# A decoder stack on eight cores: the inverse norms of the heads by one power operation on GpSimd, in place of eight steps on VectorE

## The chip, the cores and the metric

The kernel runs on the 8 cores of one Trainium2 chip, two cores for each of the four rows of the batch, with no exchange between the cores. The time is that of the slowest core, in microseconds of device time.

## What is computed

`x` is (4, 512, 128). A front does causal attention over the row and a cross attention to 77 context rows. Then comes a stack of six layers, which holds the change. In each layer, for 16 heads of 64:

```python
def l2norm(t):
    return t / jnp.maximum(jnp.linalg.norm(t, axis=-1, keepdims=True), 1e-12)
...
for i in range(DEPTH):            # DEPTH = 6
    x = attn_layer(shift_tokens(x), Wqkv[i], q_scale[i], k_scale[i], Wo[i]) + x
    x = ffn_layer(shift_tokens(x), ln_g[i], ln_b[i], W1[i], b1[i], W2[i], b2[i]) + x
...
# attn_layer: q, k, v = split(x @ Wqkv); q, k = l2norm(q) * qs, l2norm(k) * ksc; rotary; local attention in windows of 32; @ Wo
# ffn_layer: LayerNorm, @ W1, a * gelu(gate), @ W2
```

Every token needs 32 inverse norms in each layer: one for each of 16 heads of q and of k.

## The kernel before

A core holds 384 tokens as three tiles of 128 (`WTILES = 3`), so there are 18 tiles in six layers; `t` numbers them, and a tile of 128 tokens lies on the 128 partitions. The work of a tile is cut further in two halves `h` of eight heads and two kinds, q (0) and k (1). So one "half" is 128x512.

A half of q or k goes this way. TensorE projects it into PSUM (`project`, lines 895 to 897). ScalarE squares it (`squares`, L1147). VectorE multiplies it by the cosine table (`cos_part`, L1398, writes `qk_c`) and by the sine table (`sin_part`, L1405, writes `qk_s`), and sums the squares of each head (`square_sum`, L1411, writes `ssq`). When all four halves of a tile are summed, VectorE makes the 32 inverse square roots of each token in eight small steps (`root(t, n)`, n from 0 to 7, lines 153 to 166 of the helper `root_steps`: a clamp and scale, an integer shot at the root, and six multiplies of a polynomial) into `nrm`. GpSimd adds the two rotary parts (`rotate`, L1305) and multiplies by `nrm` (`normalise`, L1311). TensorE then transposes (`transpose_qk`, L905), ScalarE copies to SBUF (L1163, L1169), TensorE makes the scores (L935), VectorE takes their maximum and subtracts it (`score_max` L1441, `score_sub` L1447), ScalarE does the exponential (L1174), VectorE the sum (`prob_sum`, L1453) and its inverse (L1458), and GpSimd scales (`normalise_prob`, L1316).

The feed-forward part has an inverse root of its own per token (`ffn_root`, the same eight helper lines on 128x1 tiles named `f_w`, `f_u`, `f_c`, `f_rstd`), then `ffn_norm` (L1490, L1492, writes `f_n`), and further on `ffn_product` (L1499, writes `f_h`). `low_x` (L1389) makes the low part of the next tile's input, for which the projections wait.

The order of each engine is written out by hand: `body(step)` of each engine lists every operation of a layer, with the feed-forward part of the layer before it woven in, and each engine runs its list strictly in order. Semaphores connect the lists. On VectorE, `root(t, n)` and `ffn_root(t, n)` stand between larger operations, so that a small step need not wait for the one just ahead of it.

Three places of a layer come up below. "The first tile" is where `root(t, n)` of the layer's first tile lies among the feed-forward steps of the layer before; "the second tile" and "the third tile" are `root(t + 1, n)` and `root(t + 2, n)`.

Of the kernel before, what the change touches and what calls it, by code (L numbers as in the profile page):

```python
# [7 lines left out]
ALU = mybir.AluOpType  # L8
# [165 lines left out]
def decoder(nc, a, out):  # L174
    with ExitStack() as ctx:
        def sb(name, shape, dt=F32):
# [20 lines left out]
            qk_s=sb("qk_s", [P, 2, INNER]),  # L197
        )
# [71 lines left out]
def front(nc, part, ctx, a, k):  # L270
# [109 lines left out]
    def pool_program(pool):  # L380
        pool.memset(idle[:, 0:512], 0.0).then_inc(s_idle, 1)
        for x_part in (k["x_high"], k["x_low"]):

            pool.memset(x_part[:, 0:1].bitcast(F32), 0.0).then_inc(k["s_shift_zero"], 1)
        pool.memset(vx[:, :, :], 0.0).then_inc(s_ones, 1)
        pool.wait_ge(s_ones, 1)
        pool.memset(vx[:, 0, XF:XF + 1], 1.0).then_inc(s_ones, 1)

        pool.wait_ge(s_only, 16)
        pool.wait_ge(s_scl, 32)  # L390
        for layer in range(DEPTH):
# [330 lines left out]
def stack(nc, part, a, k, out):  # L722
# [17 lines left out]
    def sem(name):  # L740
        return part.enter_context(nc.semaphore(name))
# [10 lines left out]
    root_w = sb("root_w", [P, 2, 2 * HH])  # L752
    root_u = sb("root_u", [P, 2, 2 * HH])
    root_c = sb("root_c", [P, 2, 2 * HH])
# [25 lines left out]
    root_done, roots_ready = sem("root_steps"), sem("roots_ready")  # L780
# [73 lines left out]
    def tensor_program(pe, front_program):  # L854
# [12 lines left out]
        def transpose_x(t):  # L867
# [4 lines left out]
            if t == 0:  # L872
                pe.wait_ge(k["s_shift_zero"], 2)
# [422 lines left out]
    def pool_program(pool):  # L1296
# [15 lines left out]

        def normalise_prob(t, h):
# [4 lines left out]
        def body(step):  # L1318
# [16 lines left out]
            if on(step):  # L1335
                t = WTILES * step
                rotate(t, 0, 1)
                normalise(t, 0, 0)
# [6 lines left out]
                rotate(t + 1, 1, 0)  # L1345
                normalise(t + 1, 0, 1)
# [8 lines left out]
                rotate(t + 2, 1, 1)  # L1355
                normalise(t + 2, 1, 1)
# [17 lines left out]
    def vector_program(dve, front_program):  # L1374
# [41 lines left out]

        def root(t, n):

            if n == 0:
                for h in range(2):  # L1420
                    for kind in range(2):
                        dve.wait_ge(summed[kind][h], t + 1)
                need(dve, roots_ready, t)
            else:
                dve.wait_ge(root_done, (ROOT_STEPS - 1) * t + root_input(n))
            if n == 1:
                for h in range(2):
                    for kind in range(2):
                        need(dve, normed[kind][h], t - 1)
            ins = root_steps(dve, n, flat(ssq[:, :, :]), 1e-24, ALU.max, flat(root_w[:, :, :]), flat(root_u[:, :, :]),  # L1430
                             flat(root_c[:, :, :]), flat(nrm[:, t % 2, :, :]))
            ins.then_inc(roots_ready if n == ROOT_STEPS - 1 else root_done, 1)
# [80 lines left out]
        def body(step):  # L1513
# [3 lines left out]
            if on(step - 1):  # L1517
                t = WTILES * (step - 1)
                root(t, 3)
# [3 lines left out]
            if on(step - 1):  # L1523
                t = WTILES * (step - 1)
                root(t, 4)
# [3 lines left out]
            if on(step - 1):  # L1529
                t = WTILES * (step - 1)  # L1530
                root(t, 5)
# [9 lines left out]
            if on(step - 1):  # L1541
                t = WTILES * (step - 1)
                root(t, 6)
# [3 lines left out]
            if on(step - 1):  # L1547
                t = WTILES * (step - 1)
                root(t, 7)
# [20 lines left out]
            if on(step - 1):  # L1570
# [4 lines left out]
                root(t + 1, 0)  # L1575
                low_x(t + 2)
                root(t + 1, 1)
                score_max(t, 0)
                root(t + 1, 2)
                score_sub(t, 0)  # L1580
                root(t + 1, 3)
                sin_part(t + 1, 1, 0)
                root(t + 1, 4)
                root(t + 1, 5)
                cos_part(t + 1, 1, 1)
                root(t + 1, 6)
                root(t + 1, 7)
# [15 lines left out]
                root(t + 2, 0)  # L1603
                cos_part(t + 2, 1, 1)
                root(t + 2, 1)
                root(t + 2, 2)
                sin_part(t + 2, 1, 1)
                root(t + 2, 3)
                root(t + 2, 4)
                root(t + 2, 5)  # L1610
                root(t + 2, 6)
                score_max(t + 1, 0)
                root(t + 2, 7)
# [67 lines left out]
            if on(step):  # L1681
                t = WTILES * step
                root(t, 0)
# [9 lines left out]
            if on(step):  # L1693
                t = WTILES * step
                root(t, 1)
# [9 lines left out]
            if on(step):  # L1705
                t = WTILES * step
                root(t, 2)
# [94 lines left out]
```

## Time and profile before

| | |
|---|---|
| time, median of 3 runs | 447.34 us (447.19 to 447.48) |
| span of the profiled execution (core 6, the slowest) | 446.6 us |
| spans of the eight cores | 442.5 to 446.6 us |
| mean granted TensorE clock of the cores | 0.962 to 0.973 |
| VectorE busy | 372.7 us, 83% |
| TensorE busy | 364.0 us, 81% |
| GpSimd busy | 268.5 us, 60% |
| ScalarE busy | 268.0 us, 60% |

The profiled execution is one run of the same program. Its span, 446.6 us, and the median of the runs, 447.34 us, are 0.7 us apart: a difference of two kernels' spans can be set against a difference of their times. The front takes the first 75 us or so; the stack's layers then follow one another with the same pattern. An engine's busy share is a mean over the span, so what it is worth to free an engine must be read from the stretch where the work lies.

### The profile page before, as it was taken

Reading aid. Unit: us, or ns where it says so; the run is one execution under the profiler, and the core shown is the slowest. Engines: PE = TensorE matmul, PEld = TensorE weight load, DVE = VectorE, ACT = ScalarE, POOL = GpSimd, SP = SyncE. Lnnn points to the kernel's source line nnn. Section 1 sums busy time; section 2 is a strip of 40 time slices with the busy share of each in tenths; the row PEclk is TensorE's granted clock in tenths of the full one; section 3 lists DMA queues with packets and bytes.
Section 4 is the critical chain, followed back from the end, with each engine's and each line's share of the span. In section 5 each row is a group of like instructions: output and inputs, shape, how many; then the busy total and the mean of one; then the engine's idle time right before and its main releaser. Section 6 shows DMA issues by size and latency. Waiting matters only on the chain.

```text
span 446.6 us, 13673 instructions; the slowest of 8 cores (442.5 to 446.6 us)
## 1 busy us (share of the span) xinstructions
PE 364.0 (81%) x5292; PEld 290.6 (65%) x5292; DVE 372.7 (83%) x982; ACT 268.0 (60%) x524; POOL 268.5 (60%) x248
## 2 busy tenths in 40 slices
PE   5745889877898897899878988789898789887893
PEld 2623566566777676777667766667776678666783
DVE  2584778999789998799997899986999978999753
ACT  1441455465873776756768657677477676674751
POOL 1394233778646686746886466766479773678400
PEclk9795999999999999999999999999999999999996
DMA  8930000520004420005500055100254000120000
GB/s 188 214 146 1 0 1 2 183 71 23 1 3 139 152 81 4 1 10 198 165 4 1 3 178 167 27 4 2 55 178 139 3 3 1 37 77 23 1 10 12
DMA packets 8505, 28.00 MB, mean 63 GB/s; under 512 B 1323, under 2 KB 2296, under 8 KB 6904
## 3 DMA queue, kind: packets, MB, share of 16 engines
q1 hardware_dynamic: 8208, 26.28, 19.3%
q10 hardware_dynamic: 232, 0.83, 0.8%
q8 instruction: 43, 0.70, 0.7%
q14 instruction: 22, 0.18, 0.1%
HBM read 18.26 MB, written 0.20 MB: 41 GB/s over the span
## 4 chain that ended last, share of the span: by engine, by line
DVE 46%; PE 23%; issue 15%; ACT 7%; POOL 5%; DMA 2%; DVEq 1%; POOLq 0%; ACTq 0%
DVE ssq L1411 7%; DVE qk_c L1398 6%; POOL qk_c L1311 4%; PE banks L997 4%; DVE qk_s L1405 4%; PE banks L964 3%; PE banks L975 3%; DVE f_h L1499 2%; DVE nrm L155 2%; DVE root_u L161 2%; DVE prob L1447 2%; ACT prob L1174 2%; PE banks L905 2%; DMA front_x<-in_x 2%; DVE f_c L159 1%
## 5 line engine op out<-in xcount | busy, mean ns | idle before, releaser
L1305 POOL TENSOR_TENSOR qk_c<-qk_c,qk_s 128x512 f32<-128x512 f32 x72 | 91.9, 1283 | 59.2 <-DVE qk_s L1405 59.2
L1311 POOL TENSOR_TENSOR qk_c<-qk_c,nrm 128x512 f32<-128x512 f32 x72 | 74.0, 1045 | 26.9 <-DVE nrm L166 26.4
L905 PE MATMUL banks<-const,qk_c 128*128 128x128 f32 x288 | 43.8, 278 | 17.7 <-POOL qk_c L1311 15.6
L895 PE MATMUL banks<-w_high,x_high 128*128 128x512 f32 x108 | 47.9, 444 | 8.3 <-DVE x_low L1389 4.9
L1147 ACT ACTIVATE sq<-banks 128x512 f32<-128x512 f32 x72 | 41.5, 597 | 21.1 <-PE banks L897 20.3
L1316 POOL TENSOR_TENSOR prob<-prob,pinv 128x512 f32<-128x512 f32 x36 | 37.6, 1045 | 25.4 <-DVE pinv L1458 25.2
L1398 DVE TENSOR_TENSOR qk_c<-banks,rot 128x512 f32<-128x512 f32 x72 | 48.5, 681 | 5.2 <-ACT sq L1147 5.0
L905 PEld LDWEIGHTS banks<-const,qk_c 128*128 128x128 f32 x288 | 32.1, 141 | 26.8 <-issue 20.6
L1405 DVE TENSOR_TENSOR qk_s<-banks,rot 128x512 f32<-128x512 f32 x72 | 48.3, 677 | 0.0
L1411 DVE TENSOR_REDUCE ssq<-sq 128x8 f32<-128x512 f32 x72 | 46.2, 675 | 0.0
L267 POOL TENSOR_TENSOR w_low<-w_raw,w_high 128x512 fp32r<-128x512 f32 x36 | 44.8, 1267 | 0.0
L896 PE MATMUL banks<-w_low,x_high 128*128 128x512 f32 x108 | 42.6, 394 | 0.0
L897 PE MATMUL banks<-w_high,x_low 128*128 128x512 f32 x108 | 42.5, 393 | 0.0
L964 PE MATMUL banks<-pbd,v_back 128*64 128x64 f32 x576 | 37.3, 228 | 1.1 <-ACT pbd L1182 1.1
L1453 DVE TENSOR_REDUCE psum<-prob 128x8 f32<-128x512 f32 x36 | 24.5, 681 | 16.4 <-ACT prob L1174 16.4
L975 PE MATMUL banks<-weights,attT 128*128 128x128 f32 x288 | 36.5, 276 | 0.7
L964 PE MATMUL banks<-pbd,v_own 128*64 128x64 f32 x576 | 36.0, 222 | 0.2 <-issue 0.2
L975 PEld LDWEIGHTS banks<-weights,attT 128*128 128x128 f32 x288 | 34.4, 191 | 1.8 <-issue 1.3
L964 PEld LDWEIGHTS banks<-pbd,v_back 128*64 128x64 f32 x576 | 30.1, 137 | 6.8 <-issue 3.6
L1169 ACT COPY kT<-banks 128x512 f32<-128x512 f32 x36 | 21.0, 585 | 20.8 <-PE banks L905 20.7
L1174 ACT ACTIVATE prob<-prob 128x512 f32<-128x512 f32 x36 | 22.8, 633 | 13.9 <-DVE prob L1447 13.8
L935 PE MATMUL banks<-kT,qT 64*32 64x64 f32 x2304 | 31.0, 224 | 0.0
(163 smaller groups left out, 871.8 us busy)
## 6 DMA issues: line engine op xcount, KB each, us to landing
w_raw<-in_weights SPq DMA_DIRECT2D x6, 1536.0 KB, 6.6
v_back<-v_own SPq DMA_DIRECT2D x36, 192.0 KB, 2.9
weights<-in_weights SPq DMA_DIRECT2D x6, 1049.0 KB, 7.0
v_back<-v_own SPq DMA_DIRECT2D x24, 64.0 KB, 2.6
front_only<-in_front_consts ACTq DMA_DIRECT2D x1, 772.5 KB, 7.7
front_packed<-in_front_weights SPq DMA_DIRECT2D x1, 487.0 KB, 9.5
front_x<-in_x SPq DMA_DIRECT2D x1, 256.0 KB, 7.5
const<-in_consts SPq DMA_DIRECT2D x1, 192.0 KB, 7.8
```

The source lines that it names most:

```text
L267: pool.tensor_tensor(k["w_low"][:, cols], k["w_raw"][:, cols], k["w_high"][:, cols].bitcast(F32), ALU.subtract).then_inc(k["w_low_ready"][ ...
L895: pe.matmul(bank[b][:, :], x_high[:, tok], w_high[:, cols], start=True, stop=False)
L896: pe.matmul(bank[b][:, :], x_high[:, tok], w_low[:, cols], start=False, stop=False)
L897: pe.matmul(bank[b][:, :], x_low[:, tok], w_high[:, cols], start=False, stop=True).then_inc(projected[kind][h], 1)
L905: last = pe.transpose(bank[b][:, P * c:P * c + P], qk_c[:, t % 2, kind, P * pair:P * pair + P], ident)
L964: last = pe.matmul(dst[64 * hp:64 * hp + 64, :, wpar, :], v, pbd[:, h, 2 * hp + c // 2, :, q0:q0 + WIN], start=True, stop=True)
L975: last = pe.matmul(bank[OUT_BANK][:, 0:D], attT[:, c, :], W(t, "wo")[:, D * c:D * c + D], start=(c == 0), stop=(c == PAIRS - 1))
L1305: pool.tensor_tensor(x, x, qk_s[:, kind, cols], ALU.add).then_inc(rotated[kind][h], 1)
L1311: pool.tensor_tensor(x, x, bcast(nrm[:, t % 2, h, HH * kind:HH * kind + HH], 2, DH), ALU.mult).then_inc(normed[kind][h], 1)
L1398: dve.tensor_tensor(heads(qk_c[:, t % 2, kind, HALF * h:HALF * h + HALF]), heads(bank[PROJ_BANK[h][kind]][:, :]), bcast(table(t, 2 * kind) ...
L1405: dve.tensor_tensor(dst[:, :, ::-1, :], b, bcast(table(t, 2 * kind + 1).rearrange("p (r d) -> p r d", r=2), 1, HH), ALU.mult).then_inc(tur ...
L1411: dve.tensor_reduce(ssq[:, h, HH * kind:HH * kind + HH], heads(sq[:, h, kind, :]), AX.X, ALU.add).then_inc(summed[kind][h], 1)
```

## The change

The eight steps `root(t, n)` leave VectorE's list. GpSimd's list gets `inverse_norms(t)`: a clamp of the 128x32 sums of squares, a wait for it, and one `tensor_tensor` with the operation `pow` and an exponent of -0.5 that is broadcast from one column, into the same `nrm`. It stands once in each tile: behind `rotate(t, 0, 1)` for the first tile, behind `rotate(t + 1, 1, 0)` for the second, behind `rotate(t + 2, 1, 1)` for the third, each time right ahead of that tile's first `normalise`. The feed-forward part keeps its eight steps on VectorE.

```diff
@@ pool_program (front)
         pool.memset(idle[:, 0:512], 0.0).then_inc(s_idle, 1)
+        pool.memset(k["minus_half"][:, :], -0.5).then_inc(k["s_shift_zero"], 1)
@@ pool_program (stack)
+        def inverse_norms(t):
+            for h in range(2):
+                for kind in range(2):
+                    pool.wait_ge(summed[kind][h], t + 1)
+            n = t % 2
+            pool.tensor_scalar(root_w[:, n, :], ssq[:, :, :].rearrange("p h n -> p (h n)"), 1e-24, None,
+                               ALU.max).then_inc(clamped, 1)
+            pool.wait_ge(clamped, t + 1)
+            if t == 0:
+                pool.wait_ge(k["s_shift_zero"], 3)
+            pool.tensor_tensor(nrm[:, n, :, :].rearrange("p h n -> p (h n)"), root_w[:, n, :],
+                               k["minus_half"][:, 0:1].broadcast_to([P, 4 * HH]), ALU.pow).then_inc(roots_ready, 1)
@@ square_sum (VectorE)
             dve.wait_ge(squared[kind][h], t + 1)
+            need(dve, clamped, t)
@@ vector_program
-        def root(t, n):
-
-            if n == 0:
-                for h in range(2):
-                    for kind in range(2):
-                        dve.wait_ge(summed[kind][h], t + 1)
-                need(dve, roots_ready, t)
-            else:
-                dve.wait_ge(root_done, (ROOT_STEPS - 1) * t + root_input(n))
...
```

The rest of the diff deletes the 24 calls `root(t, n)`, `root(t + 1, n)` and `root(t + 2, n)` from VectorE's list and moves nothing else in it.

On VectorE, at the second tile, the list before reads as follows, from the last `sin_part` ahead of the roots to the first sum of exponentials.

```order
L1405 TENSOR_TENSOR qk_s<-banks,rot 128x8x2x32
L153 TENSOR_SCALAR root_w<-ssq 128x32
L1389 TENSOR_TENSOR x_low<-banks,x_high 64x128 x2
L155 TENSOR_SCALAR nrm<-root_w 128x32
L1441 TENSOR_REDUCE smax<-banks 128x8
L157 TENSOR_TENSOR root_u<-root_w,nrm 128x32
L1447 TENSOR_TENSOR prob<-banks,smax 128x512
L159 TENSOR_TENSOR root_c<-root_u,nrm 128x32
L1405 TENSOR_TENSOR qk_s<-banks,rot 128x8x2x32
L161 SCALAR_TENSOR_TENSOR root_u<-root_c 128x32
L163 SCALAR_TENSOR_TENSOR root_w<-root_c 128x32
L1398 TENSOR_TENSOR qk_c<-banks,rot 128x512
```

In the changed kernel the same stretch has the large operations alone (their lines have new numbers, 1421 for 1405, 1405 for 1389, 1414 for 1398).

```order
L1421 TENSOR_TENSOR qk_s<-banks,rot 128x8x2x32
L1405 TENSOR_TENSOR x_low<-banks,x_high 64x128 x2
L1441 TENSOR_REDUCE smax<-banks 128x8
L1447 TENSOR_TENSOR prob<-banks,smax 128x512
L1421 TENSOR_TENSOR qk_s<-banks,rot 128x8x2x32
L1414 TENSOR_TENSOR qk_c<-banks,rot 128x512
L1421 TENSOR_TENSOR qk_s<-banks,rot 128x8x2x32
```

The steps between them are gone and nothing changed places.

On GpSimd, from the rotations of the first layer's second tile to those of its third, the list before is this (L1316 is the scaling of the probabilities).

```order
L1305 TENSOR_TENSOR qk_c<-qk_c,qk_s 128x512 x2
L1311 TENSOR_TENSOR qk_c<-qk_c,nrm 128x512 x2
L1316 TENSOR_TENSOR prob<-prob,pinv 128x512
L1311 TENSOR_TENSOR qk_c<-qk_c,nrm 128x512
L1305 TENSOR_TENSOR qk_c<-qk_c,qk_s 128x512
L1316 TENSOR_TENSOR prob<-prob,pinv 128x512
L1305 TENSOR_TENSOR qk_c<-qk_c,qk_s 128x512
L1311 TENSOR_TENSOR qk_c<-qk_c,nrm 128x512
L1305 TENSOR_TENSOR qk_c<-qk_c,qk_s 128x512 x2
L1311 TENSOR_TENSOR qk_c<-qk_c,nrm 128x512 x3
```

In the changed kernel the clamp (L1318) and the power (L1323) stand ahead of each tile's first L1311.

```order
L1305 TENSOR_TENSOR qk_c<-qk_c,qk_s 128x512 x2
L1318 TENSOR_SCALAR root_w<-ssq 128x32
L1323 TENSOR_TENSOR nrm<-root_w,minus_half 128x32
L1311 TENSOR_TENSOR qk_c<-qk_c,nrm 128x512 x2
L1329 TENSOR_TENSOR prob<-prob,pinv 128x512
L1311 TENSOR_TENSOR qk_c<-qk_c,nrm 128x512
L1305 TENSOR_TENSOR qk_c<-qk_c,qk_s 128x512
L1329 TENSOR_TENSOR prob<-prob,pinv 128x512
L1305 TENSOR_TENSOR qk_c<-qk_c,qk_s 128x512
L1311 TENSOR_TENSOR qk_c<-qk_c,nrm 128x512
L1305 TENSOR_TENSOR qk_c<-qk_c,qk_s 128x512 x2
L1318 TENSOR_SCALAR root_w<-ssq 128x32
```

Between the second and the third tile's roots GpSimd has the same eight large operations as before, and then the two new ones again.

## Rows read from the trace of the kernel before

**Rows 1.** The page: busy times, and the chain that ended last by engine.
```profile
PE 364.0 (81%) x5292; PEld 290.6 (65%) x5292; DVE 372.7 (83%) x982; ACT 268.0 (60%) x524; POOL 268.5 (60%) x248
DVE 46%; PE 23%; issue 15%; ACT 7%; POOL 5%; DMA 2%; DVEq 1%; POOLq 0%; ACTq 0%
```

**Rows 2.** VectorE's groups by line and shape; first and last root step.
```profile
L155 DVE TENSOR_SCALAR nrm<-root_w 128x32 int32<-128x32 int32 x18 | 15.1, 841 | 0.2
...
L163 DVE SCALAR_TENSOR_TENSOR root_w<-root_c 128x32 f32<-128x32 f32 x18 | 3.3, 181 | 0.0
```

**Rows 3.** GpSimd's groups by line and shape.
```profile
L1311 POOL TENSOR_TENSOR qk_c<-qk_c,nrm 128x512 f32<-128x512 f32 x72 | 74.0, 1045 | 26.9 <-DVE nrm L166 26.4
...
L403 POOL TENSOR_TENSOR qk_s<-qk_s,front_xinv 128x616 f32<-128x616 f32 x6 | 7.2, 1215 | 19.3 <-DVE front_xinv L698 19.3
...
L1368 POOL MEMSET f_h<- 128x128 f32 x1 | 0.2, 194 | 0.0
...
L387 POOL MEMSET front_vx<- 77x1 f32 x1 | 0.1, 95 | 0.1
```

**Rows 4.** VectorE's timeline, second tile of a layer (start, length).
```profile
209.78 0.17 DVE L153 TENSOR_SCALAR root_w<-ssq 128x32 f32<-128x32 f32 x1
209.87 0.59 DVE L1389 TENSOR_TENSOR x_low<-banks,x_high 64x128 fp32r<-64x128 f32 x2
210.48 0.77 DVE L155 TENSOR_SCALAR nrm<-root_w 128x32 int32<-128x32 int32 x1
211.28 0.69 DVE L1441 TENSOR_REDUCE smax<-banks 128x8 f32<-128x512 f32 x1
...
212.72 0.68 DVE L1405 TENSOR_TENSOR qk_s<-banks,rot 128x512 f32<-128x512 f32 x1
...
214.85 0.19 DVE L166 SCALAR_TENSOR_TENSOR nrm<-root_w,nrm 128x32 f32<-128x32 f32 x1
```

**Rows 5.** GpSimd's timeline, second and third tile of the same layer.
```profile
213.48 1.29 POOL L1305 TENSOR_TENSOR qk_c<-qk_c,qk_s 128x512 f32<-128x512 f32 x1 [2.26 <-DVE qk_s L1405]
215.18 2.04 POOL L1311 TENSOR_TENSOR qk_c<-qk_c,nrm 128x512 f32<-128x512 f32 x2 [0.42 <-DVE nrm L166]
...
223.65 1.31 POOL L1305 TENSOR_TENSOR qk_c<-qk_c,qk_s 128x512 f32<-128x512 f32 x1
225.91 1.26 POOL L1305 TENSOR_TENSOR qk_c<-qk_c,qk_s 128x512 f32<-128x512 f32 x1 [0.95 <-DVE qk_s L1405]
228.30 3.05 POOL L1311 TENSOR_TENSOR qk_c<-qk_c,nrm 128x512 f32<-128x512 f32 x3 [1.12 <-DVE nrm L166]
```

**Rows 6.** TensorE's timeline, transposes behind GpSimd.
```profile
216.37 0.63 PE L905 MATMUL banks<-const,qk_c 128*128 128x128 f32 x4 [1.38 <-POOL qk_c L1311]
...
231.49 1.07 PE L905 MATMUL banks<-const,qk_c 128*128 128x128 f32 x8 [0.32 <-POOL qk_c L1311]
```

**Rows 7.** VectorE's timeline, feed-forward root of the second tile.
```profile
246.05 0.49 DVE L157 TENSOR_TENSOR f_u<-f_w,f_rstd 128x1 f32<-128x1 f32 x1
...
246.67 1.11 DVE L159 TENSOR_TENSOR f_c<-f_u,f_rstd 128x1 f32<-128x1 f32 x1
```

**Rows 8.** GpSimd's timeline at the same time.
```profile
244.03 3.73 POOL L267 TENSOR_TENSOR w_low<-w_raw,w_high 128x512 fp32r<-128x512 f32 x3
```

**Rows 9.** VectorE's timeline, first tile, in two successive layers.
```profile
202.29 0.31 DVE L1490 TENSOR_SCALAR f_n<-mid,f_mv,f_rstd 128x64 f32<-128x64 f32 x1
...
258.54 1.22 DVE L155 TENSOR_SCALAR nrm<-root_w 128x32 int32<-128x32 int32 x1
...
260.94 0.16 DVE L159 TENSOR_TENSOR f_c<-f_u,f_rstd 128x1 f32<-128x1 f32 x1
...
262.51 0.31 DVE L1490 TENSOR_SCALAR f_n<-mid,f_mv,f_rstd 128x64 f32<-128x64 f32 x1
```

**Rows 10.** GpSimd's timeline, first tile.
```profile
258.44 1.29 POOL L1305 TENSOR_TENSOR qk_c<-qk_c,qk_s 128x512 f32<-128x512 f32 x1 [0.91 <-DVE qk_s L1405]
262.73 1.04 POOL L1311 TENSOR_TENSOR qk_c<-qk_c,nrm 128x512 f32<-128x512 f32 x1 [3.00 <-DVE nrm L166]
```

More of the change, by code:

```diff
@@ L197, in decoder @@
             qk_s=sb("qk_s", [P, 2, INNER]),
+            minus_half=sb("minus_half", [P, 1]),
         )
@@ L751, in stack @@
     nrm = sb("nrm", [P, 2, 2, 2 * HH])
-    root_w = sb("root_w", [P, 2, 2 * HH])
-    root_u = sb("root_u", [P, 2, 2 * HH])
-    root_c = sb("root_c", [P, 2, 2 * HH])
+    root_w = sb("root_w", [P, 2, 4 * HH])
     smax = sb("smax", [P, 2, HH])
@@ L779, in stack @@
     normed = [sems(f"normed_{n}") for n in "qk"]
-    root_done, roots_ready = sem("root_steps"), sem("roots_ready")
+    clamped, roots_ready = sem("square_sums_clamped"), sem("roots_ready")
     values_ready = sems("values_ready")
@@ L872, in transpose_x @@
             if t == 0:
-                pe.wait_ge(k["s_shift_zero"], 2)
+                pe.wait_ge(k["s_shift_zero"], 3)
             bank_turn(X_BANK, x_low_ready, t + 1)
@@ L1337, in body @@
                 rotate(t, 0, 1)
+                inverse_norms(t)
                 normalise(t, 0, 0)
@@ L1345, in body @@
                 rotate(t + 1, 1, 0)
+                inverse_norms(t + 1)
                 normalise(t + 1, 0, 1)
@@ L1355, in body @@
                 rotate(t + 2, 1, 1)
+                inverse_norms(t + 2)
                 normalise(t + 2, 1, 1)
@@ L1415, in flat @@
             return ap.rearrange("p h n -> p (h n)")
-        def root(t, n):
-            if n == 0:
-                for h in range(2):
-                    for kind in range(2):
-                        dve.wait_ge(summed[kind][h], t + 1)
-                need(dve, roots_ready, t)
-            else:
-                dve.wait_ge(root_done, (ROOT_STEPS - 1) * t + root_input(n))
[L1426 to L1432, printed above, removed]
         def half_scores():
@@ L1516, in body @@
                 ffn_root(t + 2, 2)
-            if on(step - 1):
-                t = WTILES * (step - 1)
-                root(t, 3)
             if on(step - 2):
@@ L1522, in body @@
                 ffn_root(t + 2, 3)
-            if on(step - 1):
-                t = WTILES * (step - 1)
-                root(t, 4)
             if on(step - 2):
@@ L1528, in body @@
                 ffn_root(t + 2, 4)
-            if on(step - 1):
-                t = WTILES * (step - 1)
-                root(t, 5)
             if on(step - 2):
@@ L1540, in body @@
                 ffn_root(t + 2, 6)
-            if on(step - 1):
-                t = WTILES * (step - 1)
-                root(t, 6)
             if on(step - 2):
@@ L1546, in body @@
                 ffn_root(t + 2, 7)
-            if on(step - 1):
-                t = WTILES * (step - 1)
-                root(t, 7)
             if on(step - 2):
@@ L1574, in body @@
                 sin_part(t + 1, 0, 0)
-                root(t + 1, 0)
                 low_x(t + 2)
-                root(t + 1, 1)
                 score_max(t, 0)
-                root(t + 1, 2)
                 score_sub(t, 0)
-                root(t + 1, 3)
                 sin_part(t + 1, 1, 0)
-                root(t + 1, 4)
-                root(t + 1, 5)
                 cos_part(t + 1, 1, 1)
-                root(t + 1, 6)
-                root(t + 1, 7)
                 sin_part(t + 1, 1, 1)
@@ L1602, in body @@
                 square_sum(t + 2, 0, 1)
-                root(t + 2, 0)
                 cos_part(t + 2, 1, 1)
-                root(t + 2, 1)
-                root(t + 2, 2)
                 sin_part(t + 2, 1, 1)
[L1608 to L1611, printed above, removed]
                 score_max(t + 1, 0)
-                root(t + 2, 7)
                 score_sub(t + 1, 0)
@@ L1680, in body @@
                 add_attention(t + 2)
-            if on(step):
-                t = WTILES * step
-                root(t, 0)
             if on(step - 1):
@@ L1692, in body @@
                 ffn_statistics(t + 2)
-            if on(step):
-                t = WTILES * step
-                root(t, 1)
             if on(step - 1):
@@ L1704, in body @@
                 ffn_root(t + 2, 0)
-            if on(step):
-                t = WTILES * step
-                root(t, 2)
             if on(step - 1):
```

## The prediction, made before the changed kernel ran

> **What bounds the kernel now.** I read the page first: VectorE is busy for 83% of the span and holds 46% of the chain that ended last, while GpSimd is busy for 60% and holds 5% of it [rows 1]. So the change takes work from the engine that bounds and gives it to one that seems to have room. A mean over the span can't decide it, so I then read the groups by shape, and after them the timelines of one layer, engine by engine. Every layer repeats the one before at a distance of 60.22 us (L1490 of the first tile starts at 202.29 and at 262.51 [rows 9]), so one layer can be worked out and multiplied.
>
> The reader should see three things there. First, GpSimd stands still until the roots are there at every first `normalise` of a tile: 3.0, 0.42 and 1.12 us [rows 5, 10]. Second, between the second and the third tile it has no gap: from 215.18 to 224.96 its operations lie end to end, and after 0.95 us the next rotation follows [rows 5]. Third, TensorE in its turn waits for `normalise`, 1.38 us at the second tile and 0.32 us at the third [rows 6]. So GpSimd is only 60% busy, but between the rotations and the transposes it is on the path.
>
> **The price of the roots on VectorE.** The eight groups of `root` take 54.0 us in 18 tiles, from L155 with 15.1 us to L163 with 3.3 us [rows 2]: 3.0 us per tile. L155 takes 841 ns in the mean against 181 for a step of the same size. The timeline says why: at 258.54 it takes 1.22 us and ends at 259.76, just when the rotation on GpSimd ends (258.44 + 1.29 = 259.73) [rows 9, 10]. Some small VectorE steps that read SBUF are held until GpSimd's running instruction is done. `ffn_root` shows the same: `f_c`, 0.16 us long when GpSimd is idle (at 260.94 [rows 9]), takes 1.11 us at 246.67 and ends at 247.78, as GpSimd's last subtraction ends at 247.76 [rows 7, 8]. Those steps stay on VectorE.
>
> **What GpSimd gets.** Per tile: a clamp, a wait for its result, the power, and a wait for that. For the clamp the nearest rows are memsets of 1 column (95 ns) and of 128 (194 ns), and the two-input multiply. For the latter L1311 and L403 give (1215 - 1045) / (616 - 512) = 1.63 ns per column and 0.21 us fixed, so 0.26 us at 32 columns [rows 3]. I take 0.2 us. A hand-over between two operations takes about 0.1 us (from the end of L166 at 215.04 to the start of L1311 at 215.18 [rows 4, 5]). So from the end of the rotation to the start of `normalise` there are 0.4 us + p, where p is the power.
>
> No row shows p. Its lower end is that of a multiply, 0.26 us. A power is not one operation but a logarithm, a product and an exponential. VectorE needs eight passes for the special case of -1/2, and eight passes at GpSimd's 0.26 us are 2.1 us. A general power should not need less than the special case; twice as many passes, 4.2 us, are my upper end. I take p = 2.1 us, the middle of these three, as an estimate.
>
> **The second tile.** VectorE's list without the roots: `x_low` starts at 209.78 instead of 209.87; `smax` at 210.40 instead of 211.28, since L155 (0.77 us) is gone; `score_sub` must wait for the whole of `smax`, so it starts at 211.08; `sin_part(t + 1, 1, 0)` at 211.69 instead of 212.72 [rows 4]. Its rotation on GpSimd, which started at 213.48 and lasts 1.29 us [rows 5], starts at 212.45 and ends at 213.74. `normalise` starts at 213.74 + 0.4 + p = 214.14 + p, against 215.18. The gain is 1.04 - p: a loss of 1.06 us at p = 2.1.
>
> **The third tile.** Behind it come 9.78 us of operations without a gap (215.18 to 224.96), then `rotate(t + 2, 1, 1)` with 1.26 us, which waited 0.95 us for VectorE. VectorE no longer has the steps ahead of that `sin_part`, so it is in time and the rotation follows at once. `normalise` then starts at 214.14 + p + 9.78 + 1.26 + 0.4 + p = 225.58 + 2p, against 228.30 [rows 5]. The gain of the second and the third tile together is 2.72 - 2p, a loss of 1.48 us at p = 2.1. Behind it GpSimd has seven large operations in a row, and TensorE's transposes wait for them [rows 5, 6], so it is passed on. What VectorE saves beyond that (3.0 us per tile) turns into idle time.
>
> **The first tile.** Here `ffn_root(t + 2, 2)` to `(t + 2, 7)` of the layer before run in the 3.0 us in which GpSimd waits for the roots [rows 10], undisturbed: `f_c` takes 0.16 us [rows 9]. In the changed kernel GpSimd is not idle there: from 259.3 it has the clamp, at about 259.65 the power, and then two `normalise` of 1.04 us. Without L153 and L155, VectorE comes to `f_w` some 1.1 us earlier, at 259.2, and its step `f_c` meets the power, the next step the first `normalise`, a later one the second. At p = 2.1: `f_c` at 261.8, the next steps at 262.9 and at 263.9 or behind, `f_n` at 264.2 to 264.9, against 262.51: a loss of 1.7 to 2.4 us. At p = 0.26 the same reading gives `f_n` between 262.5 and 263.0. In short, the first tile loses about p. All that VectorE does next (`f_n`, and through TensorE and ScalarE the product L1499, and its own `cos_part` and sums) comes behind it, with no gap until the second tile.
>
> The Trainium skill ("SBUF — State Buffer", § Who interferes with whom) says that a VectorE instruction with two SBUF inputs and a GpSimd instruction that reads SBUF exclude each other for the whole instruction. The rows show such holds up to 1.22 us; by the rule the power, however long, would hold them too. If it did not, the first tile would lose some 0.3 us instead of 2.1, and the sum would be 9 us less.
>
> **The sum.** The second and third tile occur in six layers, the first tile with a feed-forward root beside it in five. Loss = 6 x (2p - 2.72) + 5 x p = 17p - 16.3 us. At p = 2.1 that is 19.4 us, so 446.6 + 19.4 = 466.0 for the span, and with the 0.7 us between span and median **466.7 us**. Break-even is at p = 0.96 us. The memset of the exponent (about 0.1 us, by 95 ns for one column [rows 3]) costs nothing, because GpSimd then waits 16 us for tables in the front; the added wait for `clamped` on `square_sum` costs nothing as GpSimd clamps long before VectorE sums the next tile.
>
> **The rivals.**
> A, the cheap power: the cores of GpSimd run it in one tight pass, p between 0.26 and 0.9 us. Then GpSimd's roots are ready before VectorE's were, and the kernel is **faster**: 17 x 0.26 - 16.3 = -11.9, so 435.4 us at best, 446.3 at p = 0.9. For it speaks the fixed share of GpSimd's multiply, only 0.21 us, and VectorE's 46% of the chain. Against it, that 0.96 us for 32 columns leaves 0.75 us of arithmetic, 23 ns per column, 14 multiplies' worth. The mechanism decides below p = 0.96 us. 
> C, no change: p happens to lie within 0.05 us of break-even, or GpSimd's delays are hidden by waits that I have not counted. Against the second: TensorE already waits at both places [rows 6].
>
> **How the numbers follow.** Two parts in a thousand, 0.9 us, is about what a measurement of this kernel can tell from no change. My chances: the forecast (p from 1.0 to 4.2 us) 0.50, A 0.33, B 0.12, C 0.05. Slower is the forecast and B, 0.62; faster is A, 0.33; the same, 0.05. The likeliest case's own range is 448 to 502 us. The whole range must take in most of A and leaves out the better part of B: 436 to 500 us.
>
> **What would show it.** In the profile after: the group of the power on GpSimd, its mean is p. VectorE's busy time falls by about 54 us less what the feed-forward steps gain in holds. `f_c` and the steps behind it at the first tile grow from 0.16 us to 1 us or to p. The start of the third tile's `normalise` moves against the first tile's by 2p - 2.72 more. TensorE's wait for `normalise` at the second tile grows from 1.38 us to over 2. GpSimd's idle time ahead of L1311 vanishes, and its busy time grows by 18 x (p + 0.2), 41 us. I am wrong if the power is under 0.96 us; or if it is long and VectorE's holds do not grow with it; or if the freed VectorE moves GpSimd's rotations earlier than by the 1.04 us above.

## The result, and the profile after

The changed kernel takes **516.69 us** (median of four runs, 515.86 to 517.03) against 447.32 us (447.19 to 447.48) for the kernel before on the same chip. The ratio is 1.154, with a 95% interval of 1.152 to 1.156: 69 us slower. The forecast was 466.7 us with a range of 436 to 500, so the direction was right and the size was not. What happened is rival B, the dear power. Three runs below (TensorE's waits filled, and the first ones with eight columns and with ScalarE) ran together at a time when part of the cores showed a lower clock and the kernel before took 451.77 us, so there the ratios count, and two of them were repeated on another chip.

The page of the kernel after, its busy times and the chain that ended last:

```profile
PE 394.3 (77%) x5292; PEld 320.5 (62%) x5292; DVE 330.7 (64%) x838; ACT 268.6 (52%) x524; POOL 371.1 (72%) x285
POOL 41%; PE 27%; issue 14%; DVE 13%; ACT 3%; DMA 1%; POOLq 0%; DVEq 0%; ACTq 0%
```

Against [rows 1] GpSimd has gone from 268.5 to 371.1 us of busy time and from 5% to 41% of the chain. VectorE has lost 42 us of busy time and gone from 46% to 13% of the chain. The change did what it says, and moved the bound from one engine to the other.

GpSimd's groups by line and shape in the kernel after:

```profile
L1323 POOL TENSOR_TENSOR nrm<-root_w,minus_half 128x32 f32<-128x32 f32 x18 | 98.0, 5443 | 1.5
L1311 POOL TENSOR_TENSOR qk_c<-qk_c,nrm 128x512 f32<-128x512 f32 x72 | 73.9, 1045 | 3.1
...
L1318 POOL TENSOR_SCALAR root_w<-ssq 128x32 f32<-128x32 f32 x18 | 5.3, 293 | 0.0
```

The power takes **5.44 us** per tile, in all 18 tiles within 14 ns (5437 to 5451). I had put 2.1 us, and 4.2 as the upper end. The clamp takes 0.29 us instead of 0.2. The 26.9 us in which GpSimd waited ahead of `normalise` [rows 3] are down to 3.1.

The waits, three of the kernel before and then the same three of the kernel after (total us, times, longest us):

```profile
POOL qk_c L1305 <- DVE qk_s L1405: 59.2, 28, 6.0
DVE psum L1453 <- ACT prob L1174: 16.4, 18, 1.3
PE banks L905 <- POOL qk_c L1311: 15.6, 20, 1.4
```

```profile
DVE psum L1453 <- ACT prob L1174: 86.7, 29, 6.4
PE banks L905 <- POOL qk_c L1311: 78.3, 18, 6.5
POOL qk_c L1305 <- DVE qk_s L1421: 46.2, 23, 6.0
```

TensorE's wait for `normalise` has grown by 63 us. VectorE, freed of 54 us of steps, has 70 us more of waiting for the exponential of ScalarE, which in turn gets its scores from TensorE. Both waits lead back to GpSimd's `normalise`.

GpSimd's timeline in one layer of the kernel after, the three tiles of [rows 5, 10]:

```profile
226.62 2.04 POOL L1311 TENSOR_TENSOR qk_c<-qk_c,nrm 128x512 f32<-128x512 f32 x2
...
236.59 1.29 POOL L1305 TENSOR_TENSOR qk_c<-qk_c,qk_s 128x512 f32<-128x512 f32 x1 [1.27 <-DVE qk_s L1421]
237.84 0.29 POOL L1318 TENSOR_SCALAR root_w<-ssq 128x32 f32<-128x32 f32 x1
238.22 5.44 POOL L1323 TENSOR_TENSOR nrm<-root_w,minus_half 128x32 f32<-128x32 f32 x1
243.80 2.04 POOL L1311 TENSOR_TENSOR qk_c<-qk_c,nrm 128x512 f32<-128x512 f32 x2
...
252.29 2.52 POOL L1305 TENSOR_TENSOR qk_c<-qk_c,qk_s 128x512 f32<-128x512 f32 x2
254.79 0.28 POOL L1318 TENSOR_SCALAR root_w<-ssq 128x32 f32<-128x32 f32 x1
255.15 5.45 POOL L1323 TENSOR_TENSOR nrm<-root_w,minus_half 128x32 f32<-128x32 f32 x1
260.74 3.04 POOL L1311 TENSOR_TENSOR qk_c<-qk_c,nrm 128x512 f32<-128x512 f32 x3
...
292.75 5.44 POOL L1323 TENSOR_TENSOR nrm<-root_w,minus_half 128x32 f32<-128x32 f32 x1
298.34 2.04 POOL L1311 TENSOR_TENSOR qk_c<-qk_c,nrm 128x512 f32<-128x512 f32 x2
```

From clamp to `normalise` it is one chain: 237.84, 238.22, 243.80. Between the second and the third tile the two rotations now run on without a wait, as forecast. From one layer to the next it is 298.34 - 226.62 = 71.72 us instead of 60.21: 11.5 us more, and six layers make 69 us, about the whole result.

TensorE's timeline of the kernel after, behind its waits at the first, the second and the third tile:

```profile
227.81 0.93 PE L905 MATMUL banks<-const,qk_c 128*128 128x128 f32 x4 [2.02 <-POOL qk_c L1311]
...
228.96 0.63 PE L896 MATMUL banks<-w_low,x_high 128*128 128x512 f32 x1
...
231.92 0.40 PE L896 MATMUL banks<-w_low,x_high 128*128 128x512 f32 x1
...
244.99 1.09 PE L905 MATMUL banks<-const,qk_c 128*128 128x128 f32 x4 [6.51 <-POOL qk_c L1311]
...
246.30 0.63 PE L896 MATMUL banks<-w_low,x_high 128*128 128x512 f32 x1
...
249.16 0.40 PE L896 MATMUL banks<-w_low,x_high 128*128 128x512 f32 x1
...
262.93 2.94 PE L905 MATMUL banks<-const,qk_c 128*128 128x128 f32 x12 [4.02 <-POOL qk_c L1311]
```

I had not reckoned with this: behind a wait a product of the same shape takes 0.63 us, and 3 us later 0.40. Engine busy times and granted clock (the number 1.00 or 0.91) of 60 us of the kernel before, then of the kernel after:

```profile
200.00:260.00 60.00, 51.62 (x832) 42.60 (x832) 54.37 (x144) 41.09 (x81) 40.73 (x36) 1.00 0.22 70
```

```profile
200.00:260.00 60.00, 47.81 (x663) 39.73 (x646) 42.96 (x105) 34.93 (x69) 49.84 (x35) 0.91 0.22 70
```

Before, the clock stays at 2.4 GHz; after, a part of each layer is done at 1.2 GHz. In the two windows ahead of this one the clock is 1.00 before and 0.86 after.

### The profile page after: what moved, and what is told of

The parts are those of the page before. It is cut to its first block, busy times and chain, and to the rows that moved or that the text cites. A ratio compares the mean times of both kernels' runs of the same rounds, so it can differ in the third digit from the quotient of the medians.

```text
span 514.0 us, 13603 instructions; the slowest of 8 cores (508.5 to 514.0 us)
## 1 busy us (share of the span) xinstructions
PE 394.3 (77%) x5292; PEld 320.5 (62%) x5292; DVE 330.7 (64%) x838; ACT 268.6 (52%) x524; POOL 371.1 (72%) x285
## 3 DMA queue, kind: packets, MB, share of 16 engines
q1 hardware_dynamic: 8208, 26.28, 16.5%
## 4 chain that ended last, share of the span: by engine, by line
POOL 41%; PE 27%; issue 14%; DVE 13%; ACT 3%; DMA 1%; POOLq 0%; DVEq 0%; ACTq 0%
POOL nrm L1323 19%; POOL qk_c L1305 10%; PE banks L905 6%; POOL qk_c L1311 6%; PE banks L997 3%; PE banks L964 3%; PE banks L975 2%; POOL prob L1329 2%; DVE ssq L1428 2%; PE banks L946 2%; PE banks L1015 1%; DVE qk_s L1421 1%; DMA front_x<-in_x 1%; POOL w_low L268 1%; PE banks L935 1%
## 5 line engine op out<-in xcount | busy, mean ns | idle before, releaser
L905 PE MATMUL banks<-const,qk_c 128*128 128x128 f32 x288 | 64.1, 372 | 79.6 <-POOL qk_c L1311 78.3
L905 PEld LDWEIGHTS banks<-const,qk_c 128*128 128x128 f32 x288 | 46.7, 191 | 92.9 <-issue 87.9
L1323 POOL TENSOR_TENSOR nrm<-root_w,minus_half 128x32 f32<-128x32 f32 x18 | 98.0, 5443 | 1.5
L1311 POOL TENSOR_TENSOR qk_c<-qk_c,nrm 128x512 f32<-128x512 f32 x72 | 73.9, 1045 | 3.1
L895 PE MATMUL banks<-w_high,x_high 128*128 128x512 f32 x108 | 53.6, 496 | 3.9 <-issue 3.4
L1163 ACT COPY qT<-banks 128x512 f32<-128x512 f32 x36 | 21.2, 588 | 63.9 <-PE banks L905 63.9
L896 PE MATMUL banks<-w_low,x_high 128*128 128x512 f32 x108 | 45.6, 422 | 0.0
L897 PE MATMUL banks<-w_high,x_low 128*128 128x512 f32 x108 | 45.2, 419 | 0.0
```

Of the source, the lines that this page charges most:

```text
L895: pe.matmul(bank[b][:, :], x_high[:, tok], w_high[:, cols], start=True, stop=False)
L905: last = pe.transpose(bank[b][:, P * c:P * c + P], qk_c[:, t % 2, kind, P * pair:P * pair + P], ident)
L1311: pool.tensor_tensor(x, x, bcast(nrm[:, t % 2, h, HH * kind:HH * kind + HH], 2, DH), ALU.mult).then_inc(normed[kind][h], 1)
L1323: pool.tensor_tensor(nrm[:, n, :, :].rearrange("p h n -> p (h n)"), root_w[:, n, :], k["minus_half"][:, 0:1].broadcast_to([P, 4 * HH]), AL ...
```

## The experiments

The runs stand in the order of the questions. At the end a table takes the three gaps of a layer from all of them.

**Is it the length of the power, and nothing else in the change?** The power becomes a multiply, which has the same operands, waits and place.

```diff
-                               k["minus_half"][:, 0:1].broadcast_to([P, 4 * HH]), ALU.pow).then_inc(roots_ready, 1)
+                               k["minus_half"][:, 0:1].broadcast_to([P, 4 * HH]), ALU.mult).then_inc(roots_ready, 1)
```

> The changed kernel with a multiply in place of the power (the norms are then not inverse roots; everything else stands). It is the change with a cheap power. The prediction's sum, 17p - 16.3 us, gives with p = 0.3 us a time of 436 us. The reading of the changed kernel's trace (each tile loses p less what GpSimd used to stand idle, and VectorE's small steps are not held: 6 x (3p - 5.3)) gives 421 us, if nothing else becomes the bound. If the removal of the steps from VectorE were worth nothing, it would stay at 447.

Measured: 432.11 us (431.94 to 432.75), ratio 0.963 (0.959 to 0.967). GpSimd's group of this line:

```profile
L1323 POOL TENSOR_TENSOR nrm<-root_w,minus_half 128x32 f32<-128x32 f32 x18 | 4.3, 241 | 1.5
```

The change without the power's length is 3.7% faster than the kernel before. Between this run and the changed kernel only the operation differs, and the time differs by 85 us: the power's length turns a gain of 16.5 us into a loss of 69. The forecast's sum at p = 0.24, 17 x 0.24 - 16.3 = -12.2 us, is near to the measured -16.5, but by luck: it has 0.24 us of loss at the first tile and 0.80 of gain at the second, where 2.55 of gain and 1.64 of loss were measured (the table below). The other sum of my expectation, without holds, said 421 us and is 11 us off. What it had wrong shows on GpSimd, at the second tile of one layer:

```profile
196.23 2.52 POOL L1305 TENSOR_TENSOR qk_c<-qk_c,qk_s 128x512 f32<-128x512 f32 x2 [1.89 <-DVE qk_s L1421]
...
204.59 1.28 POOL L1305 TENSOR_TENSOR qk_c<-qk_c,qk_s 128x512 f32<-128x512 f32 x1 [1.27 <-DVE qk_s L1421]
```

With a cheap operation GpSimd is early and waits for VectorE's products ahead of its rotations. The second tile's `normalise` then starts 14.30 us behind the first tile's, against 12.66 in the kernel before.

**Does the power hold VectorE's small steps?** A multiply of 2048 columns on a scratch tile takes the power's place, with the short multiply behind it.

```diff
+            pool.wait_ge(padded, t + 1)
+            pool.tensor_tensor(pad[:, :], pad[:, :], pad[:, :], ALU.mult).then_inc(padded, 1)
             pool.tensor_tensor(nrm[:, n, :, :].rearrange("p h n -> p (h n)"), root_w[:, n, :],
-                               k["minus_half"][:, 0:1].broadcast_to([P, 4 * HH]), ALU.pow).then_inc(roots_ready, 1)
+                               k["minus_half"][:, 0:1].broadcast_to([P, 4 * HH]), ALU.mult).then_inc(roots_ready, 1)
```

> The changed kernel with one plain two-input multiply of 2048 columns, some 5.2 us long, and a multiply of 32 columns in place of the power (the norms are not inverse roots). It is as long as the power, but reads SBUF all the time. If only the length on GpSimd counts, it takes what the changed kernel takes, 512 to 520 us, and VectorE's f_u and f_rstd steps at the first tile stay at 0.16 us. If a two-input GpSimd instruction holds VectorE's two-input steps for its whole length, those steps take up to 5 us there, f_n comes some 4 us later, and the time is 525 to 540 us.

Measured: 510.55 us (two runs), ratio 1.138 (1.131 to 1.144). The long multiply took 3.60 us and not the 5.2 of my expectation, so neither of its two ranges was met, and the test lies in the rows. Its group, and then one first tile on GpSimd and on VectorE:

```profile
L1327 POOL TENSOR_TENSOR pad<-pad 128x2048 f32<-128x2048 f32 x18 | 64.8, 3602 | 1.5
...
218.71 3.60 POOL L1327 TENSOR_TENSOR pad<-pad 128x2048 f32<-128x2048 f32 x1
...
218.75 3.58 DVE L160 TENSOR_TENSOR f_c<-f_u,f_rstd 128x1 f32<-128x1 f32 x1
...
223.24 0.48 DVE L166 SCALAR_TENSOR_TENSOR f_rstd<-f_u,f_rstd 128x1 f32<-128x1 f32 x1
223.75 0.97 DVE L167 SCALAR_TENSOR_TENSOR f_rstd<-f_w,f_rstd 128x1 f32<-128x1 f32 x1
224.75 0.31 DVE L1496 TENSOR_SCALAR f_n<-mid,f_mv,f_rstd 128x64 f32<-128x64 f32 x1
```

VectorE's timeline of the kernel after, at the same place of the program (the power starts at 292.75, above):

```profile
292.77 0.24 DVE L159 TENSOR_TENSOR f_c<-f_u,f_rstd 128x1 f32<-128x1 f32 x1
293.04 0.16 DVE L161 SCALAR_TENSOR_TENSOR f_u<-f_c 128x1 f32<-128x1 f32 x1
...
294.10 0.16 DVE L166 SCALAR_TENSOR_TENSOR f_rstd<-f_w,f_rstd 128x1 f32<-128x1 f32 x1
294.29 0.32 DVE L1490 TENSOR_SCALAR f_n<-mid,f_mv,f_rstd 128x64 f32<-128x64 f32 x1
```

This pair decides it. `f_c` starts 0.04 us into the multiply and lasts 3.58 us, to its end; it starts 0.02 us into the power and lasts 0.24 us. All five first tiles with a feed-forward root show 3.58 us beside the multiply and 0.21 to 0.24 beside the power. The last two steps, 0.16 us each when they are free, take 0.48 and 0.97 us beside the two `normalise` that follow the multiply. `f_n` then comes 6.0 us after the start of the long multiply (218.71 to 224.75), but 1.5 us after the start of the power. The hold is also seen in the distances. With 3.60 + 0.1 + 0.24 = 3.94 us in place of 5.44, each tile should follow the one before it 1.50 us sooner than in the changed kernel. From the first to the second tile, behind the hold, it is 19.02 us where 17.18 - 1.50 = 15.68 would be due: 3.34 us more, which is the hold (3.58 - 0.24). The layer takes 70.19 us instead of 71.72 - 4.50 = 67.22; the other layers take 70.7 to 71.4.

**How much did the relief of VectorE give back?** The kernel before keeps its eight steps, and GpSimd gets the clamp and the power too, with a result that nobody reads.

```diff
+            pool.tensor_scalar(spare_w[:, n, :], ssq[:, :, :].rearrange("p h n -> p (h n)"), 1e-24, None,
+                               ALU.max).then_inc(powered, 1)
+            pool.wait_ge(powered, 2 * t + 4)
+            pool.tensor_tensor(spare[:, n, :], spare_w[:, n, :],
+                               k["minus_half"][:, 0:1].broadcast_to([P, 4 * HH]), ALU.pow).then_inc(powered, 1)
```

> The kernel before, with the eight steps on VectorE kept and used, and the clamp and the power added on GpSimd at the same places with their results left unused. It has the change's cost without its relief. If GpSimd's length alone decides, it is within 2 us of the changed kernel's 516.7. If the relief on VectorE is worth the 1.04 us per layer that GpSimd's rotations come earlier, it is 6 us above, 523. If the relief is worth the whole 3.0 us per tile, it is 54 us above, 570.

Measured: 524.96 us (two runs), ratio 1.170 (1.163 to 1.176); the power takes 5444 ns. That is 8.3 us over the changed kernel, or 7 by the ratios, near the second of my three cases. So of 54 us of steps taken from VectorE, some 8 us came back beside the power, and the burden on GpSimd costs about 77 us by itself. This run also shows a step that meets a power well under way, on GpSimd and on VectorE:

```profile
226.46 5.44 POOL L1321 TENSOR_TENSOR spare<-spare_w,minus_half 128x32 f32<-128x32 f32 x1
...
227.34 0.16 DVE L159 TENSOR_TENSOR f_c<-f_u,f_rstd 128x1 f32<-128x1 f32 x1
```

`f_c` starts 0.88 us into the power and is not held, so it does not matter for this which of the two started first.

**Is it the wait for the first half, or GpSimd's work as a whole?** Two powers of 16 columns, each ahead of the `normalise` that needs it.

```diff
+        def power(t, h):
+            n = t % 2
+            pool.tensor_tensor(nrm[:, n, h, :], root_w[:, n, 2 * HH * h:2 * HH * h + 2 * HH],
+                               k["minus_half"][:, 0:1].broadcast_to([P, 2 * HH]), ALU.pow).then_inc(half_root[h], 1)
```

> The changed kernel with the power split in two of 16 columns, one for each half of the heads, the second one put just ahead of the first normalise that needs it. If the power costs by the column (170 ns each), each takes 2.7 us; if its cost is fixed, 5.4 us each. If what counts is how long TensorE waits for a tile's first normalise, each tile wins up to 2.7 us, and the time falls to 470 to 495 us. If GpSimd's whole work between rotations and the next tile's rotations is the bound, it wins next to nothing: 512 to 520 us.

Measured: 513.08 us (512.33 to 515.63), ratio 1.144 (1.139 to 1.149). The group of the power:

```profile
L1327 POOL TENSOR_TENSOR nrm<-root_w,minus_half 128x16 f32<-128x16 f32 x36 | 104.8, 2911 | 1.5
```

From 16 to 32 columns it is (5443 - 2911) / 16 = 158 ns per column, with 0.38 us fixed. TensorE gets its first operand some 2.5 us earlier, and the kernel gains less than 1%. GpSimd's whole work bounds, far more than the wait for one piece of it. The test is not quite clean, since the split costs the fixed share twice and adds 6.8 us of GpSimd time (104.8 against 98.0): the earlier start by itself may be worth up to some 11 us.

**What does the lower clock cost?** Matmuls of no use fill TensorE's waits ahead of its transposes: 14, 50 and 30 at the first, second and third tile.

```diff
+            for _ in range(FILL.get((t % WTILES, h, kind), 0)):
+                pe.matmul(bank[b][:, 0:2 * P], ident_r[:, :], mask_r[:, 0, :], start=True, stop=True)
             pe.wait_ge(normed[kind][h], t + 1)
```

> The changed kernel with idle multiplications of 256 columns on TensorE into the bank that the transposes are about to write, where it waits for a tile's first normalise: 14 at the first tile (waits 2.0 us), 50 at the second (6.5 us), 30 at the third (4.0 us). If the TensorE clock, which falls to 1.2 GHz for some microseconds behind these waits, costs time on the path, the granted clock comes back to about 0.97 and the time falls by up to 1.9 us per layer at the first tile, 11 us in all, to about 505. If that half speed is hidden behind GpSimd, the time stays at 516 to 518.

Measured: 510.25 us (506.85 to 511.02), ratio 1.129 (1.124 to 1.133). GpSimd's group of the rotation, and the last of the three windows:

```profile
L1308 POOL TENSOR_TENSOR qk_c<-qk_c,qk_s 128x512 f32<-128x512 f32 x72 | 91.6, 1283 | 37.8 <-DVE qk_s L1424 37.8
```

```profile
200.00:260.00 60.00, 55.78 (x738) 48.34 (x738) 43.03 (x105) 34.14 (x68) 51.99 (x37) 1.00 0.22 70
```

The clock is at 1.00 again, and GpSimd waits 8.4 us less for VectorE's products. By the ratios the kernel gains 11 us, by the medians 6. So stretches at 1.2 GHz are on the path, and 6 to 11 of the 69 us are theirs. Of the 2.2 us of a layer that come back, 1.7 lie between the first and the second tile, 0.5 between the third and the next first, and none between the second and the third, though the longest wait (6.51 us) stands there.

**Where does the change break even?** The power for 8 of the 32 columns, a multiply for the other 24.

```diff
+            flat = nrm[:, n, :, :].rearrange("p h n -> p (h n)")
+            pool.tensor_tensor(flat[:, 8:], root_w[:, n, 8:],
+                               k["minus_half"][:, 0:1].broadcast_to([P, 4 * HH - 8]), ALU.mult)
+            pool.tensor_tensor(flat[:, 0:8], root_w[:, n, 0:8],
+                               k["minus_half"][:, 0:1].broadcast_to([P, 8]), ALU.pow).then_inc(roots_ready, 1)
```

> The changed kernel with the power on 8 of the 32 columns and a multiply on the other 24 (the norms are not inverse roots). By the two measured lengths, 5.44 us for 32 columns and 2.91 for 16, the power takes 0.38 + 8 x 0.158 = 1.64 us; with the multiply the roots take 2.0 us. The prediction's sum, which has VectorE's small steps held by the power at the first tile, gives 17 x 2.0 - 16.3 = 17.7, 465 us. A straight line between the run with the multiply (432.1 us at 0.3) and the changed kernel (516.7 at 5.44), 16.5 us of time per us of power, gives 460 us. The sum without the holds, 6 x (3p - 5.3), gives 452 us.

The first run gave 453.38 us, ratio 1.001 (0.999 to 1.004). The repetition:

> The kernel with the power on 8 columns once more, since the chip of the first time was disturbed. That time its fast runs stood at 1.0011 of the kernel before, so 447 to 449 us are expected; the sum without holds gives 452, the straight line 460.

Measured: 447.99 us (447.53 to 451.36, ten runs), ratio 1.000 (0.997 to 1.003). GpSimd's groups:

```profile
L1326 POOL TENSOR_TENSOR nrm<-root_w,minus_half 128x8 f32<-128x8 f32 x18 | 30.1, 1673 | 0.0
...
L1324 POOL TENSOR_TENSOR nrm<-root_w,minus_half 128x24 f32<-128x24 f32 x18 | 4.1, 226 | 1.5
```

The two together take about 1.87 us, and the kernel is neither faster nor slower. Break-even is at 1.9 us, not at the 0.96 us of the forecast, and the time is below all three of my expectations for this run. Above it a microsecond of power costs 69 / (5.44 - 1.87) = 19 us; below it, from the multiply of 0.24 us, only 16.5 / 1.63 = 10 us. Below it a shorter operation only lets GpSimd wait longer for VectorE, as the run with the multiply showed.

**Does one tile alone behave so?** The kernel before, with the power only for the first tile of each layer; the other two keep VectorE's steps.

```diff
+            pool.wait_ge(clamped, t // WTILES + 1)
...
+            pool.tensor_tensor(nrm[:, t % 2, :, :].rearrange("p h n -> p (h n)"), clamp_w[:, :],
+                               k["minus_half"][:, 0:1].broadcast_to([P, 4 * HH]), ALU.pow).then_inc(roots_ready, 1)
...
-                root(t, 3)
+                pass
```

> The kernel before with the power on GpSimd for the first tile of each layer alone; the second and the third keep the eight steps on VectorE. By the prediction's reading of the first tile (the power holds VectorE's small feed-forward steps, a loss of p in five layers) it is 27 us slower than before, 474 us, and those steps take up to 5 us. By the reading of the changed kernel's trace (the steps are not held; the power and its clamp, 5.8 us with the hand-overs, fill the 3.0 us in which GpSimd stood idle and delay normalise by the other 2.8 us) it is at most 6 x 2.8 = 17 us slower, 464 us, and less as far as VectorE and TensorE, which get ahead by 1 us there, make up for it.

Measured: 461.88 us (461.42 to 463.68), ratio 1.032 (1.030 to 1.034): 14 us slower. The forecast's holds would have made it 27. `f_c` takes 0.22 us beside the power in all five first tiles. What is left is GpSimd's own arithmetic: p + 0.4 less the 3.0 us in which it had waited [rows 10], 2.84 us a tile and 17 us in six; the next gap gives back 0.95 us (the table below). The power's group:

```profile
L1321 POOL TENSOR_TENSOR nrm<-clamp_w,minus_half 128x32 f32<-128x32 f32 x6 | 32.6, 5442 | 0.5
```

**Another engine for the roots.** ScalarE had been busy for 60% of the span, no less than GpSimd, and held 7% of the chain [rows 1]; whether it has room has to be read where the roots are due. In the kernel before, the roots of the second and third tile are computed there as Exp(-1/2 Ln(x)), without the clamp; the first tile keeps VectorE's eight steps, since ScalarE is then in the middle of the feed-forward part with another table loaded. One table that holds both functions is loaded by hand, so that there are 12 loads as before.

```diff
+            act.activation(logs[:, :], ssq[:, :, :].rearrange("p h n -> p (h n)"), ACT.Ln).then_inc(logs_made, 1)
+            act.wait_ge(logs_made, 2 * (t // WTILES) + t % WTILES)
+            act.activation(out, logs[:, :], ACT.Exp, scale=-0.5).then_inc(roots_ready, 1)
...
-                root(t + 1, 0)
```

> The kernel before with the roots of the second and the third tile of each layer made on ScalarE, as the exponential of -1/2 times a logarithm, two small activations from one table set that also serves the softmax; the eight steps stay on VectorE for the first tile, GpSimd gets nothing. The clamp of 1e-24 is left out for those two tiles. If what the change was after, relief of VectorE at these two places, is worth what the run with the cheap multiply shows, less the first tile, normalise starts 1.3 us earlier at the second tile and 3.3 us in all at the third, 20 us over six layers: 425 to 435 us. If ScalarE's queue becomes the wait in its place (its square, copies and exponentials come 0.5 us later), it gains less than 5 us: 442 to 450.

The first run gave 433.80 us, ratio 0.954 (0.948 to 0.960). The repetition:

> The kernel with the second and third tile's roots on ScalarE once more, since the chip of the first time was disturbed. That time it stood at 0.954 of the kernel before; undisturbed cores had spans of 422 to 425 us. If these are its real time, 424 to 428 us; if the first ratio holds, 427.

Measured: **427.25 us** (426.95 to 428.13), ratio 0.954 (0.953 to 0.955). It beats both kernels. ScalarE's timeline at the second tile, and GpSimd's:

```profile
204.72 1.28 ACT L136 ACT_TABLE_LOAD   x1
206.01 0.23 ACT L1186 ACTIVATE logs<-ssq 128x32 f32<-128x32 f32 x1
206.28 0.23 ACT L1188 ACTIVATE nrm<-logs 128x32 f32<-128x32 f32 x1
...
205.49 1.29 POOL L1329 TENSOR_TENSOR qk_c<-qk_c,qk_s 128x512 f32<-128x512 f32 x1 [1.27 <-DVE qk_s L1429]
206.72 2.06 POOL L1335 TENSOR_TENSOR qk_c<-qk_c,nrm 128x512 f32<-128x512 f32 x2
```

ScalarE makes the roots in 0.5 us while GpSimd still rotates, so GpSimd goes from the rotation to `normalise` with no gap (206.72), where it waited 0.42 us before [rows 5]. The longest wait of TensorE for `normalise` is 0.7 us instead of 1.4.

The three gaps of a layer, from the start of one tile's first `normalise` to that of the next (us, all from GpSimd's timelines, in the layer that begins near 200 us; the last column is their sum):

| kernel | 1st to 2nd | 2nd to 3rd | 3rd to 1st | layer |
|---|---|---|---|---|
| before | 12.66 | 13.12 | 34.43 | 60.21 |
| multiply instead of power | 14.30 | 11.73 | 31.88 | 57.91 |
| eight columns | 13.32 | 13.33 | 33.79 | 60.44 |
| ScalarE for two tiles | 11.19 | 11.11 | 34.69 | 56.99 |
| first tile only | 11.71 | 13.10 | 37.06 | 61.87 |
| after | 17.18 | 16.94 | 37.60 | 71.72 |
| two halves | 15.46 | 17.40 | 37.89 | 70.75 |
| TensorE's waits filled | 15.51 | 16.94 | 37.08 | 69.53 |
| long multiply | 19.02 | 15.75 | 35.42 | 70.19 |
| steps on VectorE and power | 17.07 | 17.78 | 37.40 | 72.25 |

## Why the prediction was wrong in size

**What bounds: right.** VectorE held the chain, but GpSimd between rotation and `normalise` was the place to look at, and that is where the time went.

**The price of the power: this is the step that failed.** I took 2.1 us, between a multiply (0.26) and twice eight passes (4.2); it is 5.44. The forecast's own sum at 5.44 is 17 x 5.44 - 16.3 = 76 us, 523 us in all, against 516.7 measured. So this term alone moves the sum by 57 us, 17 for each microsecond, and the error was 50. Its upper end was weak. The passes of VectorE say nothing about how another engine computes a power, and no row shows that it is a logarithm, a product and an exponential there. With no row for the operation, the upper end should have been left far more open, or rival B given more than 0.12. The rule of about 3 operations per cycle in the Trainium skill ("GPSIMD Engine Reference", § 3.1 Elementwise — side-by-side cycle accounting), which stood beside rival A, does not agree with the trace at the 80 operations that I had taken from no row: 0.7 us by it, an estimate, against 5.44 in the run.

**The second tile: the right place, and agreement that is luck.** The step said a loss of p - 1.04 = 4.40 us; the gap grew by 4.52. But with TensorE's clock kept up it grows by 2.85, so the step by itself gives about 1.5 us too much, and some 1.7 us are TensorE at half speed, of which it knew nothing. They are lost behind the wait of 2.02 us at the first tile (granted clock 0.50 from 228 to 231 us), whose slow products come ahead of the second tile's rotations. With two halves the clock is 1.00 at that place, and the gap grows by 2.80. The slow products behind the wait of 6.51 us lie in the next gap, which is 16.94 us with the waits filled and without. With the multiply the step misses the other way: it gives 0.80 us less, and the gap grew by 1.64, because GpSimd then waits for VectorE's products.

**The third tile: right.** The step said p - 1.68 = 3.76 us more; it is 3.82, the same with the clock kept up. No gap between the tiles, no wait ahead of the second rotation.

**The first tile: about the right form, by a mechanism that did not act.** I had VectorE's feed-forward steps held by the power, `f_n` late by p, a loss of p in five layers. `f_c` took 0.24 us. `f_n` was not late: in the kernel after it starts 4.05 us ahead of the first `normalise` (294.29 and 298.34), in the kernel before 0.22 us ahead (262.51 and 262.73 [rows 9, 10]). The gap grew by 3.17 us, close to what GpSimd itself adds there, 5.44 + 0.4 - 3.0 = 2.84. The forecast named "if it is long and VectorE's holds do not grow with it" as a way to be wrong, and so it came. The Trainium skill's rule ("SBUF — State Buffer", § Who interferes with whom), on which this step leaned, agrees with the trace for the multiply of 3.60 us (a hold of 3.58) and not for the power (0.21 to 0.24); the measurement decides.

**Break-even: wrong by a factor of two.** With the first tile's loss as p + 0.4 - 3.0, a layer loses 3p - 5.3, which is zero at 1.8 us; the run with eight columns has it at 1.9. This account was made from the changed kernel's trace, and what it gives elsewhere is uneven. For the change it gives 6 x 11.0 = 66 us against 69 measured, but with the clock kept up a layer loses 69.53 - 60.21 = 9.3 us and not 11.0, so part of that is luck. What it said ahead of three results was 3 us too slow for the first tile alone, 4 too slow for eight columns, and 11 too fast for the multiply.

**What would show it.** TensorE's wait at the second tile over 2 us (6.51), and GpSimd's idle time ahead of L1311 gone: as said. GpSimd's busy time was to grow by 41 us, and grew by 103, which is 18 x (5.44 + 0.29). VectorE's was to fall by 54 us and fell by 42: the groups' times count records that overlap their neighbour's twice, as L153 with `x_low` in [rows 4].

## What to carry to other kernels

An engine that is 60% busy on average can be on the path at just the place where the new work goes: read the timeline between its input and its consumer, and work out from it the price at which the change breaks even. Here the forecast was 1 us and the runs gave 1.9, and an operation with no row in the trace is worth one run by itself before a kernel is built on it. When it comes out dear, the relief may still be right (the multiply showed 3.7%), and another engine with slack at that moment can take the work, as ScalarE did.

## What the runs showed of the hardware

- A power of two operands on GpSimd takes 1.67 us for 8 columns, 2.91 for 16 and 5.44 for 32: 158 ns per column. A multiply of 32 columns takes 0.24 us, a clamp 0.29.
- GpSimd's multiply of 2048 columns holds a VectorE step with two operands for 3.58 of its 3.60 us; a power of 5.44 us holds the same step for none of it (0.24 us at its start and 0.16 when the step comes 0.88 us later, against 0.16 with GpSimd idle). Why the power differs was not tried.
- The long multiply took 3602 ns, 1.76 ns per column; from two shorter rows I had worked out 1.63 ns.
- Behind waits of 2.0, 6.5 and 4.0 us TensorE ran at 1.2 GHz for some microseconds (0.63 instead of 0.40 us for a product of the same shape), and in the kernel before, whose longest wait for `normalise` was 1.4 us, the granted clock stayed at 1.00 from 80 to 440 us. With its waits filled by matmuls of no use the kernel was 6 to 11 us faster.
